# One exponential over both score banks instead of one for each bank

**Profiler page.** The page is one execution under the profiler, slowest core; times in us unless marked ns, Lnnn a source line. Parts: engine busy times, 40 slices in busy tenths (PEclk is TensorE's granted clock), DMA queues, the critical chain, the costliest instruction groups (busy, mean ns, idle before and its releaser), DMA issues. The chain is left out here.

```text
span 2859.1 us, 46750 instructions
## 1 busy us (share of the span) xinstructions
PE 2609.1 (91%) x14542; PEld 1385.6 (48%) x14542; DVE 2406.5 (84%) x4587; ACT 2159.4 (76%) x4257; POOL 2328.2 (81%) x1932
## 2 busy tenths in 40 slices
PE   3587787779999999999999999799999999999989
PEld 2122222345555555555555555455555555555544
DVE  6899999979999999999999998678877777777756
ACT  4554555459999999999999999676777777777746
POOL 1498999859999999999999999577777777777757
PEclk8899999989999999999999999999999999999999
DMA  2466666435555555555555554599999999999960
GB/s 85 126 178 182 162 158 163 131 99 125 134 131 134 133 133 134 132 128 133 129 133 133 133 130 104 91 168 173 184 186 187 185 185 186 185 187 185 185 118 34
DMA packets 744683, 414.95 MB, mean 145 GB/s; under 512 B 689777, under 2 KB 701041, under 8 KB 743922
## 3 DMA queue, kind: packets, MB, share of 16 engines
q1 hardware_dynamic: 744434, 411.96, 67.2%
HBM read 234.93 MB, written 5.90 MB: 84 GB/s over the span
## 5 line engine op out<-in xcount | busy, mean ns | idle before, releaser
L1323 POOL TENSOR_TENSOR p_lo<-p,p_hi 128x768 f16<-128x768 f32 x432 | 711.7, 1648 | 95.6 <-ACT p L1140 95.3
L1614 ACT ACTIVATE p_rows<-s_ps,max_neg,escale 128x1024 f32<-128x1024 f32 (+1 forms) x576 | 483.8, 840 | 243.3 <-DVE max_neg L1636 238.2
L1796 POOL TENSOR_TENSOR u<-p_rows,xt 128x512 f16<-128x512 f32 (+2 forms) x384 | 478.9, 1279 | 129.5 <-DVE xt L1661 129.5
L1139 ACT ACTIVATE p_hi<-s_ps,escale 128x384 f16<-128x384 f32 x864 | 513.7, 595 | 64.1 <-PE s_ps L921 52.4
L1626 DVE TENSOR_REDUCE max_parts<-s_ps 128x1 f32<-128x512 f32 (+1 forms) x720 | 430.6, 633 | 142.0 <-PE s_ps L1516 138.0
L1211 DVE TENSOR_REDUCE max_parts<-max_ps 128x1 f32<-128x384 f32 x864 | 467.2, 546 | 95.5 <-PE max_ps L935 78.0
L1140 ACT ACTIVATE p<-s_ps,escale 128x384 f32<-128x384 f32 x864 | 513.5, 594 | 0.0
L1305 POOL TENSOR_TENSOR ch<-h,xt 128x384 f32<-128x384 f32 x384 | 385.3, 1003 | 2.8 <-issue 2.7
L624 POOL TENSOR_TENSOR ch<-h,c_sb 128x512 f32<-128x512 f32 (+1 forms) x320 | 362.8, 1165 | 6.9 <-DVE h L597 3.6
L1166 DVE TENSOR_TENSOR_SCAN h<-da,state,dbx 128x384 f32<-128x384 f32 x320 | 320.7, 1002 | 5.8 <-ACT da L1048 3.8
L1796 POOL TENSOR_TENSOR ur<-p_rows,xt 128x1024 f16<-128x1024 f32 x192 | 239.9, 1282 | 88.4 <-DVE xt L1661 87.7
(11 more groups left out here) (282 smaller groups left out, 5338.0 us busy)
## 6 DMA issues: line engine op xcount, KB each, us to landing
rows<-rows_dram SPq DMA_DIRECT2D x384, 384.0 KB, 5.1
dx_rows<-rows_dram SPq DMA_DIRECT2D x256, 256.0 KB, 4.1
dx_rows<-rows_dram SPq DMA_DIRECT2D x64, 128.0 KB, 2.9
xin<-in_xin SPq DMA_DIRECT2D x1, 2304.0 KB
xres<-in_xin SPq DMA_DIRECT2D x2, 1152.0 KB, 7.9
pT_hi<-xt SPq DMA_TRANSPOSE x144, 4.8
out<-out_sb SPq DMA_DIRECT2D x8, 256.0 KB, 2.0
wqkvT<-in_wqkvT SPq DMA_DIRECT2D x1, 1536.0 KB, 7.0
```

Source lines behind the costliest of these rows:

```text
L1139: nc.scalar.activation(p_hi[:, n % PR, j, :], src, ACT.Exp, scale=sc).then_inc(exp_hi, 1)
L1323: nc.gpsimd.tensor_tensor(p_lo[:, n % PR], p32[:, n % PR], p_hi[:, n % PR], ALU.subtract).then_inc(lo_in, 1)
L1614: nc.scalar.activation(to_32, src, ACT.Exp, scale=head(T), bias=mneg[:, n % 2:n % 2 + 1]).then_inc(exp_in, 1)
L1796: nc.gpsimd.tensor_tensor(p_lo[n % PH][:, lo:hi], p32[:, k % PX, 0:hi - lo], p_hi[:, n % PH, lo:hi], ALU.subtract).then_inc(lo_in, 1)
```

**Timings so far.**

| what | value |
|---|---|
| time, median of 3 runs | 2859.82 us (2859.27 to 2864.64) |
| profiled execution | 2860.98 us, span 2859.1 us |
| busy over the span | PE 91%, DVE 84%, ACT 76%, POOL 81% |
| TensorE clock granted, whole span | 0.977 of full speed |
| from 1000 to 1100 us | PE 99.48, DVE 91.10, ACT 93.89, POOL 91.79 us busy; clock 1.00 |
| first and last start of a score matmul (L921) | 634.1 and 1789.3 us |
| POOL product of the scan (L1305), from 1000 to 1500 us | x167, 167.6 us, mean 1004 ns |
| `sum_y` matmuls (L878), from 1000 to 1500 us | x336, 31.4 us, mean 492 ns |

**Reference program.**

```python
qkv = x @ w_qkv                       # x: layer-normed tokens
scores = jnp.einsum('bhid,bhjd->bhij', q, k) * d ** (-0.5)
A = jax.nn.softmax(scores, axis=-1)   # 2304 keys for each query
z = jnp.einsum('bhij,bhjd->bhid', A, v)
return z.transpose(0, 2, 1, 3).reshape(B, N, h * d) @ w_out + b_out
```

**Modification.** In image 0's attention ScalarE no longer loops over the two banks of a step. It waits for both score tiles, then takes one exponential of 2 x 384 = 768 columns into `p_hi` and one into `p32`. `exp_in` is raised by two at the end of the second. TensorE's order and its waits are unchanged, as is `sps` with its two banks.

```diff
                     if is_turn(T):
                         sc = escale[:, T // NC:T // NC + 1]
                         n = T * KP + kp
-                        for j in range(2):
-                            src = sps[:, j, 0:W]
-                            act.wait_ge(s_ready, 2 * n + j + 1)
-                            if j == 0 and n >= PR:
-                                act.wait_ge(pv_done, n - PR + 1)
-                                act.wait_ge(lo_in, n - PR + 1)
-                            nc.scalar.activation(p_hi[:, n % PR, j, :], src, ACT.Exp, scale=sc).then_inc(exp_hi, 1)
-                            nc.scalar.activation(p32[:, n % PR, j, :], src, ACT.Exp, scale=sc).then_inc(exp_in, 1)
+                        src = sps[:, 0:2, 0:W]
+                        act.wait_ge(s_ready, 2 * n + 2)
+                        if n >= PR:
+                            act.wait_ge(pv_done, n - PR + 1)
+                            act.wait_ge(lo_in, n - PR + 1)
+                        nc.scalar.activation(p_hi[:, n % PR], src, ACT.Exp, scale=sc).then_inc(exp_hi, 1)
+                        nc.scalar.activation(p32[:, n % PR], src, ACT.Exp, scale=sc).then_inc(exp_in, 2)
                         if kp < DT and DT * T + kp + 1 < DT * NF:
                             decay(DT * T + kp + 1)
```

**After the run.** The edit cost 13.3% of the run time.

The kernel after took 3245.84 us (median of 4 runs, 3240.93 to 3248.64), the kernel before 2862.23 us (2859.27 to 2865.79). The ratio is 1.1332 (95% interval 1.1314 to 1.135; the two medians give 1.134): 384 us or 13% slower.

What follows compares the result with a forecast made beforehand. TensorE set the pace before; after, TensorE and ScalarE form a serial loop of 3.6 us a step. Turns of 32.5 instead of 24.1 us add 405 us, put at 425 us with copies and clock: 3285 us, range 3230 to 3370 us.

Steps and rivals of the forecast that it cites:

- TensorE set the pace before: Image 0's attention: 14 matmuls 0.165 us apart, 2.3 us, plus once-a-turn work fill TensorE's 2.67 us step; ScalarE nearly as full.
- The other way out: Image 0's attention: TensorE's waits for exponentials shrink with ScalarE's shorter work, nothing else changes, about 2820 us; chance of faster 0.02.
- VectorE and GpSimd stay out of the way: Beside image 0's attention: VectorE at 2.65 us a step and GpSimd at 1.65 + 1.00 us stay under 3.6 us.
- The length of the loop: TensorE and ScalarE on two score banks: 0.05 + 1.8 + 0.03 + 1.7 us, in all 3.6 us a step.
- What sticks out in a turn: Per turn: the step with weighted sums last saves three matmuls, 0.5 us; `sum_y` exceeds its slack by about 0.4 us.
- The term that was mis-sized: Some steps lose more to copies and a clock that may sag in idle gaps: 425 us in place of 405 us.
- the turn of 32.5 us: Image 0's attention: a turn takes 9 x 3.6 = 32.5 us instead of 24.1 us; 48 turns add about 405 us.

**Why the prediction was right.**

The forecast was slower, 3285 us in a range of 3230 to 3370 us; measured were 3245.84 us against 2862.23 us. A turn is nine steps, a step two key tiles, and there are 48 turns.

**The main cause: the score banks were no longer double-buffered.** TensorE and ScalarE share two PSUM banks for the scores. Before, they were handed over one at a time, so TensorE filled one while ScalarE emptied the other. The merged exponential needs both full and releases both at its end. TensorE then can't start before the last exponential has ended, and ScalarE can't start before TensorE has gone through ten matmuls. The trace after shows both halves: ScalarE waits 556.3 us in total for the last score matmul (52.4 us before), TensorE 350.2 us for the last exponential (1.6 us before), and a step takes 3.58 us instead of 2.67 us. The granted TensorE clock was 0.978 over the span against 0.977 before, so the clock has no part in it. Putting the four narrow exponentials back but keeping the handovers of the pair gave 3362.47 us. With the fp32 exponential alone cut in two, so that one bank is released before the other, the kernel took 3122.69 us. To free a bank for the scores, two kernels were made that leave out the factor B of image 1's scan: with two score banks that kernel took 3241.26 us, and with a third, the wide exponentials kept, 2919.21 us. So it is the handover on two banks that costs, and not the width of the instruction. Of the 380 us that two banks cost, against 2861.57 us for the kernel before, 58 were left with three, where the second tile of a step still waits for the whole last pair; that this wait is all of the 58 us is not shown.

The Trainium skill, PSUM — Partial Sum Buffer, section "PSUM bank collisions raise a hardware error", says that the hardware does not arbitrate between two engines on one bank, and tells the programmer to guard each bank and quadrant of partitions with semaphores, or more simply each bank. No run here shows such a collision; in all these kernels TensorE writes a score bank only after the exponentials that read it.

**That TensorE set the pace before: right.** It was busy for 99.48 of 100 us from 1000 to 1100 us. ScalarE's busy time over the span fell from 2159.4 to 2049.0 us and the kernel still lost 384 us. No run shortened ScalarE's work alone with the old handovers, so that this would have gained nothing is argued and not shown. Inside the serial loop ScalarE's time does count: with the new handovers the wide exponentials were worth 3362.47 - 3245.84 = 117 us. The other way out that was named, 2820 us from shorter waits, was said to need a bank that is free while the exponential runs; even with a third bank the time was 2919.21 us.

**That VectorE and GpSimd stay out of the way: right.** From 1300 to 1400 us of the kernel after they were busy for 73.20 and 70.12 of 100 us. The forecast's 2.65 us a step for VectorE is a sum of durations that overlap; busy for 91.10 of 100 us before, it had 2.43 us of work in a step of 2.67 us.

**The length of the loop: right to 0.02 us.** It was forecast as 3.6 us: 1.7 us for the pair of exponentials, 1.8 us for ten matmuls, and the two handovers. In the trace the pair takes 1201.63 + 0.89 - 1200.83 = 1.69 us, TensorE starts 0.06 us later and ScalarE again 1.83 us after that. The wide exponential, estimated from two other shapes at 0.90 us, took 901 and 893 ns. The Trainium skill, ScalarE: Activation LUTs, section "What ACT_TABLE_LOAD costs", gives 186 ns plus 93 ns for a pointer operand plus 0.833 ns a column, an estimate of 919 ns at 768 columns; the trace agrees within 3%.

**What sticks out in a turn: right in kind, one term too large.** In one step of a turn the three matmuls of the first tile's weighted sum come last, outside the loop, and this was to save 0.5 us. `sum_y`, the 16 matmuls that sum up image 1's scan, was to stick out by 0.4 us. This is part of a turn of the kernel after, five steps by the starts of their `p_hi` exponentials:

```profile
1208.00 0.90 ACT L1138 ACTIVATE p_hi<-s_ps,escale 128x768 f16<-128x768 f32 x1 [1.05 <-PE s_ps L921]
1211.66 0.90 ACT L1138 ACTIVATE p_hi<-s_ps,escale 128x768 f16<-128x768 f32 x1 [1.60 <-PE s_ps L921]
1215.24 0.90 ACT L1138 ACTIVATE p_hi<-s_ps,escale 128x768 f16<-128x768 f32 x1 [1.21 <-PE s_ps L921]
1219.05 0.90 ACT L1138 ACTIVATE p_hi<-s_ps,escale 128x768 f16<-128x768 f32 x1 [1.62 <-PE s_ps L921]
1222.15 0.90 ACT L1138 ACTIVATE p_hi<-s_ps,escale 128x768 f16<-128x768 f32 x1 [0.54 <-PE s_ps L921]
1225.73 0.90 ACT L1138 ACTIVATE p_hi<-s_ps,escale 128x768 f16<-128x768 f32 x1 [1.39 <-PE s_ps L921]
```

The step with `sum_y` is 1219.05 - 1215.24 = 3.81 us, 0.23 us over the ordinary 3.58 us, and the next, with the weighted sums last, 3.10 us, 0.48 us under it. Of the others, the one from 1208.00 took 3.66 us, 0.08 us over; why is open. The first and the last of the 864 starts of the last score matmul lie 431 steps and one tile (1.1 us) apart, so a turn took 9 x (1537.2 - 1.1) / 431 = 32.1 us; 32.5 us had been forecast.

**The term that was mis-sized.** The turns were to add 405 us, and 20 us were put on top for copies on ScalarE and for a clock that may sag in the idle gaps. Next to nothing of that came. The copies and the decay exponential (of image 1's scan) run in the time in which ScalarE waits anyway, and the granted clock stayed at its level of 2.4 GHz (these columns are the window, its length, the busy time of PE, PEld, DVE, ACT and POOL, then the granted clock, and last the share and rate of the DMA engines):

```profile
1300.00:1400.00 100.00, 77.61 (x484) 42.10 (x483) 73.20 (x131) 64.41 (x98) 70.12 (x54) 1.00 0.41 100
```

TensorE is busy for only 77.61 of 100 us here, and the granted clock is 1.00. The gain in time was forecast as 425 us and measured as 384 us, 41 us less. Of these, 20 are the allowance, and the rest is the turn of 32.5 us. Its own terms give less: nine steps of 3.6 us, less 0.5 us, plus 0.4 us, are 32.3 us, so 0.2 us a turn was a slip of the sum (10 us over 48 turns). The rounding of 3.58 to 3.6 us is worth 9 us and the 0.17 us of `sum_y` 8 us. The step of 3.66 us and the smaller saving of 0.48 us take back 5 us, which leaves 22 us where 21 are to be explained.

**What to carry to other kernels.**

Before merging two instructions that each empty a buffer, count the buffers: one wide instruction over a pair needs a second pair to fill, or at least one buffer that is free while it runs. If there is none, the producer and the consumer run one after the other, and the step costs the sum of their chains; here that sum, read from the trace before the change was made, came within 0.02 us of the measured step. A saving on an engine that does not set the pace need not reach the end, while a handover that is made coarser can cost the pace itself; here 110 us less work on ScalarE came with 384 us more time.

**What the runs showed of the hardware that was not expected.**

Moving VectorE's operands from PSUM to SBUF slowed both VectorE and GpSimd. In one kernel the narrow exponentials and their handovers of before were kept, and only the operands of image 1's scan were laid out anew: `dbx` and the rows of B in SBUF, six more copies on ScalarE, and three loaded rows in place of four. It took 3265.9 us. From 1000 to 1500 us the product of two fp32 operands of 128x384 that both lay in SBUF took 1120 ns on average, instead of 553 ns with one of them and its result in PSUM. The scan took 1637 ns instead of 1002 ns, and GpSimd's 128x768 difference 1981 ns instead of 1648 ns. The maximum over a PSUM bank, which has one input and none in SBUF, kept its 540 ns (546 before).

In these traces the place of the operands did not slow an instruction by itself. First the scan and the product in this kernel over the whole span (durations in ns, least/median/most), then some of them in the timeline beside GpSimd's instructions:

```profile
L1178 DVE TENSOR_TENSOR_SCAN h<-da,state,dbx x320: 1000/1922/2404, 895.7 to 2187.3; 128x384 f32<-128x384 f32 x160
L1165 DVE TENSOR_TENSOR dbx<-b_rows,rows x384: 541/1169/1792, 633.9 to 2185.5; 128x384 f32<-128x384 f32 x192
```

```profile
1002.85 1.96 POOL L1335 TENSOR_TENSOR p_lo<-p,p_hi 128x768 f16<-128x768 f32 x1
1003.70 1.92 DVE L1178 TENSOR_TENSOR_SCAN h<-da,state,dbx 128x384 f32<-128x384 f32 x1
...
1014.42 1.67 POOL L1335 TENSOR_TENSOR p_lo<-p,p_hi 128x768 f16<-128x768 f32 x1
1014.97 1.53 DVE L1165 TENSOR_TENSOR dbx<-b_rows,rows 128x384 f32<-128x384 f32 x1
1016.89 1.00 DVE L1178 TENSOR_TENSOR_SCAN h<-da,state,dbx 128x384 f32<-128x384 f32 x1
...
1018.03 1.00 POOL L1317 TENSOR_TENSOR ch<-h,xt 128x384 f32<-128x384 f32 x1 [1.94 <-PE pv_ps L956]
```

The scan that began at 1016.89, while GpSimd stood idle (1016.09 to 1018.03), took 1.00 us, as before the move. The one that began at 1003.70, beside GpSimd's difference, took 1.92 us, and it ended 0.81 us after the difference did. From 1000 to 1520 us, 9 of 128 scans ran with no GpSimd instruction beside them, at 1.00 us each, and 8 of 128 products, at 0.54 us each; the others took 1.67 and 1.16 us on average. So it is the two engines that hold each other up when both read SBUF.

The Trainium skill, SBUF — State Buffer, section "Who interferes with whom", says that a VectorE instruction with two inputs in SBUF contends with a GpSimd instruction that reads SBUF, and that one with at most one such input does not, outside VectorE's two-port modes. By that rule, the product and the scan contend in that layout and the maximum doesn't; the trace agrees, with 1120 instead of 553 ns and 1637 instead of 1002 ns for the first two and 540 instead of 546 ns for the third.
